# Attention scores in split form: Q and K as rounded part and remainder, stacked to 64 rows through DRAM, with the steps of a slot reordered

**Profiler page.** The page is one execution under the profiler, slowest core; times in us unless marked ns, Lnnn a source line. Parts: engine busy times, 40 slices in busy tenths (PEclk is TensorE's granted clock), DMA queues, the critical chain, the costliest instruction groups (busy, mean ns, idle before and its releaser), DMA issues. The chain is left out here.

```text
span 1724.1 us, 31892 instructions
## 1 busy us (share of the span) xinstructions
PE 1316.7 (76%) x7686; PEld 894.8 (52%) x7687; DVE 1203.4 (70%) x2442; ACT 698.4 (41%) x2002; POOL 667.2 (39%) x632
## 2 busy tenths in 40 slices
PE   0034469898898888997587871699999999999476
PEld 0034455555565555654254540577777777777222
DVE  7999926575665656666587772477777777777487
ACT  3354416564555556666122220233333333333233
POOL 7467521010010100100166673566666666666100
PEclk9996579898998889977698885799999999999788
DMA  3000020000000000000200010677777777776696
GB/s 91 0 1 0 0 75 10 10 8 9 7 11 10 9 7 8 7 7 1 71 25 19 23 21 1 197 261 263 261 251 266 267 244 233 236 263 229 259 407 232
DMA packets 56050, 185.38 MB, mean 108 GB/s; under 512 B 16720, under 2 KB 17617, under 8 KB 53650
## 3 DMA queue, kind: packets, MB, share of 16 engines
q1 hardware_dynamic: 25554, 106.40, 18.7%
q0 software_dynamic: 30400, 77.84, 13.1%
HBM read 212.12 MB, written 50.95 MB: 153 GB/s over the span
## 5 line engine op out<-in xcount | busy, mean ns | idle before, releaser
L552 ACT ACTIVATE b_E<-b_pS,b_negmax 128x256 f32<-128x256 f32 x512 | 235.4, 472 | 225.8 <-DVE b_negmax L478 225.8
L478 DVE TENSOR_REDUCE b_negmax<-b_pS 128x2 f32<-128x512 f32 x256 | 172.3, 674 | 203.6 <-PE b_pS L624 203.6
L1425 PE MATMUL d_pG<-d_W,d_XT 128*128 x1280 | 304.2, 381 | 0.2 <-issue 0.2
L1425 PEld LDWEIGHTS d_pG<-d_W,d_XT 128*128 128x128 f32 x1280 | 231.3, 191 | 25.9 <-issue 0.8
L1293 POOL DMA_INDIRECT d_X<-h,d_sourcec x168 | 163.2, 971 | 96.2 <-issue 74.8
L1302 POOL DMA_INDIRECT choices<-d_Y,d_destc x160 | 162.6, 1016 | 85.0 <-issue 72.3
L312 PE MATMUL a_ps<-a_G,a_U 128*64 128x32 f32 x1024 | 58.1, 294 | 160.6 <-DVE a_U L244 127.5
L1439 PE MATMUL d_pY<-d_W,d_interT 128*128 x320 | 165.5, 599 | 3.0 <-DVE d_Y L1261 2.4
L620 PE MATMUL b_pS<-b_kr,b_qm 32*128 32x256 f32 x1024 | 158.8, 431 | 6.2 <-issue 6.2
L1251 DVE RECIPROCAL d_inter<-d_inter 128x128 f32<-128x128 f32 x160 | 152.4, 953 | 5.5
L850 POOL DMA_INDIRECT lists<-c_entryc,c_pos x128 | 126.5, 988 | 64.7 <-issue 48.0
(11 more groups left out here) (259 smaller groups left out, 2398.0 us busy)
## 6 DMA issues: line engine op xcount, KB each, us to landing
d_W<-in_w_experts SPq DMA_DIRECT2D x160, 768.0 KB
e_G<-choices SPq DMA_DIRECT2D x16, 2048.0 KB, 10.9
b_qm<-b_xr SPq DMA_DIRECT2D x128, 32.0 KB, 2.0
h<-y SPq DMA_DIRECT2D x16, 256.0 KB
out<-e_o SPq DMA_DIRECT2D x16, 256.0 KB, 9.2
d_X<-h,d_sourcec POOLq DMA_INDIRECT x168, 4.1
choices<-d_Y,d_destc POOLq DMA_INDIRECT x160, 4.4
a_C<-in_c SPq DMA_DIRECT2D x4, 512.0 KB, 9.8
```

The source lines that it names most:

```text
L478: V_.tensor_reduce(negmax[:, j % 2, g], pS[:, j % 2, g], AX.X, ALU.max, negate=True).then_inc(s_max, 1)
L552: ins = A_.activation(E[:, j % 2, g, s], pS[:, j % 2, g, s], ACT.Exp, bias=negmax[:, j % 2, g, s:s + 1], accum_out=sums[:, j % 2, g, s:s + 1])
L1425: ins = T_.matmul(pG[:, u % 2, 0:2 * INTER], XT[:, u % 2, j * P:(j + 1) * P], W[:, bass.ds(at, 1), j * 2 * INTER:(j + 1) * 2 * INTER].rear ...
```

**Timings so far.**

| what | value |
|---|---|
| median of 3 runs | 1737.41 us |
| the profiled execution's own time | 1726.02 us |
| its span in the trace | 1724.1 us |
| TensorE matmul busy, whole span | 1316.7 us (76%) |
| VectorE busy | 1203.4 us (70%) |
| ScalarE busy | 698.4 us (41%) |
| GpSimd busy | 667.2 us (39%) |
| mean granted TensorE clock | 0.891 of full speed |

**Reference program.**

```python
qkv = x @ w_qkv.T
q, k, v = jnp.split(qkv, 3, axis=-1)          # 16 heads of 32
q = apply_rope(q, cos, sin)
k = apply_rope(k, cos, sin)
q1, q2 = jnp.split(q, 2, axis=-1)             # 16 features each
k1, k2 = jnp.split(k, 2, axis=-1)
def sdpa(qh, kh):
    scores = jnp.einsum('bhqd,bhkd->bhqk', qh, kh) * scaler + add_mask
    p = jax.nn.softmax(scores, axis=-1)
    return jnp.einsum('bhqk,bhkd->bhqd', p, v)
out = sdpa(q1, k1) - lam * sdpa(q2, k2)
...
```

**Modification.** Q and K are no longer multiplied in fp32. After the rotation GpSimd copies each of them into a float32r tile (the rounded part) and subtracts that from the fp32 value (the remainder). The sync engine writes both parts to a DRAM tensor with one DMA and reads them back with eight, so that each head pair has 64 rows per head: rounded and remainder of Q by rounded and remainder of K, in all four combinations. A score is then one 64-row float32r matmul, two of them on different row halves; the mask's matmul comes first and opens the sum. The zeroed Q buffers and their memset are gone. In a slot TensorE now goes: scores, values, projection pieces, transposes; the transposes come three slots behind instead of two (D has four buffers), the values four instead of three, and the last output six instead of five. The copy of the next sequence's features is moved to the last slot of the sequence two ahead of its use, and VectorE's first step of the rotation to the end of its slot.

```diff
-        xr = sb("xr", [P, 2, 2, SEQ])
-        qm = [sb(f"qm{i}", [P, 2, 2, 2, SEQ]) for i in range(2)]
-        kr = [sb(f"kr{i}", [P, 2, 2, SEQ]) for i in range(2)]
+        split = sb("split", [P, 2, 2, SEQ], F32R)
+        qk = [sb(f"qk{i}", [P, 2, 2, 4, 2, SEQ], F32R) for i in range(2)]
...
-        D = sb("D", [P, 2, 2, SEQ])
+        D = sb("D", [P, 4, 2, SEQ])
...
-                sp.wait_ge(s_zero, 2)
-
-                def part(b, par):
+
+                def stack(b, par):
                     for t in range(2):
-                        sp.wait_ge(s_xr, (b * 4 + (2 * t + 1)) * 2)
-                        for i in range(P // 16):
-                            rows = slice(16 * i, 16 * i + 16)
-                            sp.dma_start(qm[par][rows, i % 2, t], xr[rows, t]).then_inc(s_qm[t], 16)
-                by_batch(nc.sync, part)
+                        for x in range(2):
+                            sp.wait_ge(s_split, (b * 4 + (2 * t + x + 1)) * 2)
+                            sp.sem_inc(passed_s, 1)
+                            if not (isinstance(b, int) and b == 0):
+                                sp.wait_ge(s_stack[t], b * STACKED)
+                                sp.sem_inc(passed_s, 1)
+                            sp.dma_start(parts[x, t].rearrange("c p n -> p c n"),
+                                         split[:].bitcast(F32).rearrange("p c s n -> p c (s n)")).then_inc(s_kept[x], 16)
+                            sp.wait_ge(s_kept[x], (b * 2 + (t + 1)) * 16)
+                            sp.sem_inc(passed_s, 1)
+                            for g in range(2):
+                                for k in range(4):
+                                    low = k % 2 if x == 0 else k // 2
+                                    rows = slice(64 * g + 16 * k, 64 * g + 16 * (k + 1))
+                                    sp.dma_start(qk[par][rows, x, t].bitcast(F32).rearrange("p m s n -> p m (s n)"),
+                                                 parts[x, t, low, 64 * g:64 * g + 64].rearrange("(m d) n -> d m n", d=16)).then_inc(s_stack[t], 16)
+                by_batch(nc.sync, stack)
...
                             pool.wait_ge(s_rm, r + 1)
-                            if x == 0 and not (isinstance(b, int) and b == 0):
-                                pool.wait_ge(s_qm[t], b * P)
-                            out = xr[:, t] if x == 0 else kr[par][:, t]
-                            nc.gpsimd.tensor_tensor(out[:, 0], mul[:, 0, 0], mul[:, 1, 1], ALU.subtract).then_inc(s_xr, 1)
-                            nc.gpsimd.tensor_tensor(out[:, 1], mul[:, 0, 1], mul[:, 1, 0], ALU.add).then_inc(s_xr, 1)
-
-                for i in range(2):
-                    nc.gpsimd.memset(qm[i][:], 0.0).then_inc(s_zero, 1)
+                            nc.gpsimd.tensor_tensor(mul[:, 0, 0], mul[:, 0, 0], mul[:, 1, 1], ALU.subtract).then_inc(s_xr, 1)
+                            nc.gpsimd.tensor_tensor(mul[:, 0, 1], mul[:, 0, 1], mul[:, 1, 0], ALU.add).then_inc(s_xr, 1)
+                            if not (isinstance(r, int) and r == 0):
+                                pool.wait_ge(s_kept[1 - x], (b * 2 + (t + x)) * 16)
+                            pool.wait_ge(s_xr, r * 2 + 2)
+                            pool.sem_inc(passed, 1)
+                            nc.gpsimd.tensor_copy(split[:, 0], mul[:, 0]).then_inc(s_split, 1)
+                            pool.wait_ge(s_split, r * 2 + 1)
+                            nc.gpsimd.tensor_tensor(split[:, 1], mul[:, 0], split[:, 0].bitcast(F32), ALU.subtract).then_inc(s_split, 1)
...
-                    dve.wait_ge(s_xr, r * 2)
+                    dve.wait_ge(s_split, r * 2)
...
                     now, last = behind(c, par, j, 0), behind(c, par, j, 1)
-                    begin, mid, _ = pieces(DVE_PIECES, c, j)
-                    for p in begin:
-                        rope(c + 1, *p[1:])
+                    after = pieces(DVE_PIECES, c, j)[END]
...
-                            V_.scalar_tensor_tensor(D[:, l2, g], E[:, l2, g, 1], mixw[:, l2, g:g + 1], E[:, l2, g, 0],
+                            V_.scalar_tensor_tensor(D[:, jl % 4, g], E[:, l2, g, 1], mixw[:, l2, g:g + 1], E[:, l2, g, 0],
                                                     ALU.mult, ALU.add).then_inc(s_d, 1)
+                    for p in after:
+                        rope(c + 1, *p[1:])
...
-                    now, turned = behind(c, par, j, 0), behind(c, par, j, 2)
-                    begin, mid, _ = pieces(ACT_PIECES, c, j)
-
-                    def piece(p):
-                        if p[0] == "take":
-                            take(c + 1)
-                        else:
-                            values(c + 1, p[1], 1 - par)
-                    for p in begin:
-                        piece(p)
+                    now, turned = behind(c, par, j, 0), behind(c, par, j, LAG_T)
+                    if j == HEAD_PAIRS - 1 and not (isinstance(c, int) and c >= BATCH - 2):
+                        take(c + 2)
+                    for p in pieces(ACT_PIECES, c, j)[START]:
+                        values(c + 1, p[1], 1 - par)
...
-                        pe.wait_ge(s_xr, c * 8 + 4 * (t + 1))
-                        pe.wait_ge(s_qm[t], c * P + P)
+                        pe.wait_ge(s_stack[t], c * STACKED + STACKED)
                     if j == 1 and isinstance(c, int) and c == 0:
                         pe.wait_ge(s_rm, 4)
                     pe.wait_ge(s_exp, m * 2 + 1)
                     pe.wait_ge(s_exp, m * 2 + 2)
+                    for g in range(2):
+                        T_.matmul(pS[:, j % 2, g, :, u * P:(u + 1) * P], identb[:], bc(maskb[:, u], 1, 2),
+                                  start=True, stop=False, skip_group_check=True)
                     for s in range(2):
                         for g in range(2):
-                            at = 32 * (pair // 2 * 2 + g)
-                            T_.matmul(pS[:, j % 2, g, s], qm[par][at:at + 32, pair % 2, t, s, u * P:(u + 1) * P],
-                                      kr[par][at:at + 32, t, s], start=(s == 0), stop=False, skip_group_check=True)
-
-                    for g in range(2):
-                        T_.matmul(pS[:, j % 2, g, :, u * P:(u + 1) * P], identb[:], bc(maskb[:, u], 1, 2),
-                                  start=False, stop=True, skip_group_check=True).then_inc(s_scores, 1)
+                            rows = slice(64 * g, 64 * g + 64)
+                            ins = T_.matmul(pS[:, j % 2, g, s], qk[par][rows, 0, t, pair, s, u * P:(u + 1) * P],
+                                            qk[par][rows, 1, t, pair, s], start=False, stop=(s == 1), skip_group_check=True)
+                            if s == 1:
+                                ins.then_inc(s_scores, 1)
...
-                    now, mixed, turned = behind(c, par, j, 0), behind(c, par, j, 2), behind(c, par, j, LAG_PV)
+                    now, mixed, turned = behind(c, par, j, 0), behind(c, par, j, LAG_T), behind(c, par, j, LAG_PV)
                     begin, mid, end = pieces(PE_PIECES, c, j)
                     for p in begin:
                         project(c + 1, *p[1:])
                     if now:
                         scores(now[0], now[3], j, par)
+                    if turned and turned[2] % 2 == 1:
+                        values_of(*turned)
+                    for p in mid:
+                        project(c + 1, *p[1:])
...
                     if mixed:
                         _, _, jm, mm = mixed
                         pe.wait_ge(s_d, mm * 2 + 6)
                         pe.wait_ge(s_dt, mm)
                         for g in range(2):
                             for kt in range(2):
-                                ins = T_.transpose(pT[:, g, kt], D[:, jm % 2, g, kt * P:(kt + 1) * P], cst("ident"))
+                                ins = T_.transpose(pT[:, g, kt], D[:, jm % 4, g, kt * P:(kt + 1) * P], cst("ident"))
                         ins.then_inc(s_t, 1)
-                    for p in mid:
-                        project(c + 1, *p[1:])
...
-        at = 32 * (pair // 2 * 2 + g) + 16 * (pair % 2)
+        at = 64 * g + 16 * pair
...
-LAG_PV, LAG, HEAD_PAIRS = 3, 5, HEADS
+LAG_T, LAG_PV, LAG, HEAD_PAIRS = 3, 4, 6, HEADS
 QUAD, HALF = 4, HEADS // 2
+STACKED = 16 * 16
 START, MID, END = 0, 1, 2
 PLAN = dict(
     chunks=((0, 1, 3, 4), (8, 9, 11, 12), (16, 17, 19, 20), (24, 25, 27, 28), (32, 33, 35, 36), (40, 41, 43, 44)),
-    read=(6, 13, 21, 30, 37, 45),
+    read=(5, 14, 21, 29, 38, 45),
 )
-PE_PIECES, DVE_PIECES, ACT_PIECES = {}, {}, {(0, START): [("take",)]}
+PE_PIECES, DVE_PIECES, ACT_PIECES = {}, {}, {}
```

More of the change, by code:

```diff
@@ L323, with attention_phase @@
 INIT_LAMBDA = 0.8
-def attention_phase(nc, hT, y, wq, wq_loaded, w_qkv, rope_in, lambdas, consts):
+def attention_phase(nc, hT, y, wq, wq_loaded, w_qkv, rope_in, parts, lambdas, consts):
     with ExitStack() as ctx:
@@ L357, in attention_phase @@
```

(39 more changed lines are left out.)

**Outcome.** Faster: a run takes 4.2% less time than it did.

The changed kernel took 1667.52 us, the median of 4 runs (1666.28 to 1669.73), against 1738.2 us before: 70.7 us less, a ratio of 0.9583 with a 95% interval of 0.9544 to 0.9622.

A forecast was written before the change was run, and what follows sets the result against it. TensorE was taken to set the pace, with VectorE the next floor. Gains of 78 and 5 us less costs of 17 and 5 made 61 us off 1737: 1677 us predicted, range 1630 to 1735.

The forecast's parts named there:

- slots 0.7 us shorter: Attention slots with projections: 4.55 us each before, expected about 3.85 us, above a VectorE floor near 3.4 us.
- 78 us over the 112 slots with projections: Gain of 0.7 us a slot over these slots; some 5 us more expected in the last sequence's 16.
- 0.8 us freed by float32r: TensorE's scores, 1.22 us a slot in fp32, were to need about a third of that as float32r.
- taking out some waits for the mixed softmax (D): Transposes moved to the slot's end with one more slot of lag remove some waits for D; no separate size given.
- TensorE's 86% busy: From 300 to 700 us TensorE sets the pace, busy some 3.9 us of each 4.55 us slot.
- 17 us for the split and the round trip through DRAM: Cost at the attention's start, for four tensors, one after the other; set against the gain per slot.
- The terms given for the 17: Per tensor: two GpSimd passes (about 2.2 us), a DRAM write, eight reads of about 6 us to issue.
- The 5 us for the longer drain and for the two engines meeting: Cost of the longer drain and of DVE and GpSimd meeting more often, 5 us together.
- the slower case: Less matmul work drops TensorE's clock from 0.91 towards 0.71, stretching remaining work by a quarter; about 1755 us, slower chance 0.12.
- the trips come late in each sequence: Part of the slower case: DRAM round trips late in each sequence; otherwise later sequences were given several slots of slack.

**Why the time fell as forecast, for another reason than forecast.**

**The main cause is the reordering, and in it one copy.** With the reordering alone, and every score still in fp32, the kernel took 1683.62 us, 57.9 us less than the kernel before it; the whole change brought 70.7. With nothing but ScalarE's copy of the next sequence's features moved to an earlier slot it took 1701.6 us, 39.1 us less. Before, ScalarE made that copy in a sequence's first slot, behind the previous slot's exponentials, while TensorE's first projection piece, ahead of the scores, needed it: TensorE stood 3.71 us at that place, and six times in all, 22.3 us together.

**The wait is paid twice.** Behind it the granted clock fell to half: 0.50 from 324 to 328 us in the trace of before, the lower level of 1.2 GHz, after these 3.71 us without a matmul, and the four scores of a slot took 2.08 us for 1.13. With the copy moved, the clock at this place stayed 1.00 and the scores took 1.13 us. Over 300 to 650 us the reordering alone raised the granted clock from 0.91 to 0.98.

The Trainium skill, "TensorE: Matmul & The Clock Gate", Part 1, says that a gate sets the clock by how busy TensorE has been lately, with 1.2 GHz as the idle state; the 0.50 behind the wait agrees.

**Where the forecast erred.** Forecast were slots 0.7 us shorter, 78 us over the 112 slots with projections, with 0.8 us freed by float32r as the source; the reordering stood beside it without a price of its own, as taking out some waits for the mixed softmax (D). The step that failed is this source of the gain. The matmuls did become shorter, 0.50 us for 1.13 in a slot's timeline. But with the same kernel and the type alone put back to fp32 the time was 1702.93 us, so the type is worth 35.4 us. Between these two, TensorE's busy time per slot falls from 3.67 to 3.08 us (315.87 us in 86 slots, 295.78 in 96), and its idle time rises from 0.40 to 0.57 us; a part of what the shorter scores free turns into waiting. The rest came from the reordering, and there not from D first of all: the wait for the feature copy, which the forecast did not have, was worth four times as much by itself (39.1 us) as the later transposes and values (10.5 us). The forecast also took TensorE's 86% busy as work; a part of it was work at half clock behind its waits, which the mean of a group hides. With the reordering alone, and the same fp32 scores, a slot's busy time fell from 4.00 us (304.17 in 76 slots) to 3.64 (323.62 in 89).

**The start was sized nearly rightly, but not in its terms.** Forecast were 17 us for the split and the round trip through DRAM at the first sequence. The trace has two waits of 7.78 and 7.59 us for the stacked rows, and without the first sequence's trip (its Q and K set to zeros) the kernel took 1646.89 us, 20.6 us less than the changed one. Between the fp32 kernels with and without split and trip the difference is 19.3 us. The terms given for the 17 do not make it: four tensors with 2.2 us on GpSimd and 6 us of issuing reads each are 32.8 us before any write. Of these, the two GpSimd passes over 512 columns took 2.2 us as forecast (0.84 and 1.33 us), though 729 ns for 256 columns would have given 2.9; the first two tensors' reads took 3.62 and 4.75 us to issue. The 5 us for the longer drain and for the two engines meeting were not run by themselves.

**How it adds up.** On top of the reordering the new scores bring 16.1 us net (1683.62 to 1667.52): 35.4 for the type, less 19.3 for the split and the trip. On top of the new scores the reordering brings 38.2 us: the split with float32r but the old order took 1705.74 us, 35.7 less than before. So the reordering is the larger part either way, though the type's 35.4 us would come close to it if the trip were free. The two halves' gains by themselves, 57.9 and 35.7, come to 93.6 and not to 70.7, so they overlap; which wait takes the difference back was not shown, and what the copy alone is worth beside the new scores was not run. Differences against 1667.52 us are good to about 3 us, for the kernel before took 1738.2 us beside the changed kernel and 1741.47 us beside these others.

**That the sum came out is in part luck.** In the traces the six sequences between the first and the last, 96 slots, took 428.7 us before and 350.7 after (from row maximum to row maximum): 78 us, or 0.81 a slot, the sum that was forecast for 112 slots. The first sequence, whose 16 slots were counted in as well, took 68.9 and 66.4 us, since its own stacked rows come late. A larger gain per slot, from another source, and a dearer start came out near the forecast.

**What the slower case feared did not come.** The clock was expected to fall with less matmul work, towards 0.71. From 300 to 650 us it was 0.96, and before it 0.91. There it went with the order and not with the amount of work: the kernel before, with 4.00 us of TensorE's time a slot, and the split with the old order, with 3.33, both had 0.91; the reordering with all its fp32 scores had 0.98. Nor did the trips come late in each sequence: TensorE waited for stacked rows twice at the start, 15.4 us, and by the trace in none of the later seven sequences. Two pauses in the middle of sequences, for which the trace names no releaser, stay unexplained; they came to 6.2 us before (3.1 and 3.1) and to 10.1 after (3.2 and 6.9).

**Within the reordering** the later transposes and values alone gave 10.5 us (1730.25 us): the waits for the mixed softmax in front of the transposes went, and a wait of the values for a PSUM bank came (18.5 us in 350; in the changed kernel it is TensorE's largest, 30.5 us). The remaining 8 us of the 57.9 (57.9 - 39.1 - 10.5) were not run by themselves; the moved steps of the rotation, the new slots in which the projections are read out, and interaction between the parts are left there.

**What to carry to other kernels.**

Before a busy engine's work is shortened, look in its timeline for the one long wait that returns at each turn of the outer loop, and add to it the slower matmuls behind it; here moving one copy a sequence, 1.07 us long, was worth 39 us. A busy share of TensorE is to be read together with the granted clock, since half-clock work counts as busy. And when a change bundles an order and a data type, run each alone: the total can come out as forecast while the parts do not.

**What the runs showed of the hardware.**

A slot's four fp32 scores took 1.13 us on 32 rows (the kernel before) and the same 1.13 us on 64 rows (the changed kernel with fp32 scores), so the doubled rows cost nothing there; as float32r the 64-row ones took 0.50 us. And after a wait of 3.71 us without a matmul the granted clock was 0.50 from 324 to 328 us, though TensorE was busy for all of these 4 us.
